# Pair products of a gated mixing layer: nine terms of each sum side by side, summed by VectorE alone

**Profile.** One profiled execution on the slowest core, in us unless ns is written; L12 is line 12 of the kernel. 1 busy time (PEld: TensorE's weight loads), 2 busy tenths in 40 slices (PEclk: granted clock), 3 DMA queues, 4 the chain that ended last, 5 costly groups with the idle time before them and its releaser, 6 DMA issues.

```text
span 128.3 us, 2277 instructions; the slowest of 8 cores (126.9 to 128.3 us)
## 1 busy us (share of the span) xinstructions
PE 113.2 (88%) x792; PEld 100.3 (78%) x792; DVE 94.8 (74%) x248; ACT 57.4 (45%) x147; POOL 58.3 (45%) x72
## 2 busy tenths in 40 slices
PE   6993998999999999999999999799068998999960
PEld 6882757799999999799898999689056787987950
DVE  0208594879866789898999856769978998766831
ACT  3100308807930698653372964967104253126600
POOL 0000344999695593439709890483943400101001
PEclk9999599988888999999999999999998699999999
DMA  3799969995689920003998100000000000000101
GB/s 91 93 283 419 318 249 300 225 298 206 142 277 341 346 92 0 0 5 137 268 321 301 40 0 0 0 5 5 0 0 0 0 0 0 5 0 0 41 0 41
DMA packets 8122, 15.55 MB, mean 121 GB/s; under 512 B 560, under 2 KB 4272, under 8 KB 8112
## 3 DMA queue, kind: packets, MB, share of 16 engines
q1 hardware_dynamic: 8112, 15.42, 38.6%
HBM read 15.16 MB, written 0.26 MB: 120 GB/s over the span
## 4 chain that ended last, share of the span: by engine, by line
PE 48%; DVE 18%; DMA 15%; issue 9%; ACT 4%; SPq 2%; POOL 1%; POOLq 0%; DVEq 0%; ACTq 0%
DMA gu_raw<-in_gu 9%; DMA consts<-in_consts 6%; DVE u L1023 5%; PE bank L368 5%; PE bank L398 5%; PE bank L370 4%; PE bank L369 4%; PE bank L464 3%; PE bank L424 3%; PE bank L366 3%; PE bank L465 2%; PE bank L525 2%; PE bank L526 2%; PE bank L605 2%; DVE bank L916 2%
## 5 line engine op out<-in xcount | busy, mean ns | idle before, releaser
L910 DVE TENSOR_TENSOR crossed<-bank,consts 128x512 f32<-128x512 f32 x16 | 11.0, 690 | 10.8 <-DMA consts<-in_consts 4.8
L1228 POOL TENSOR_TENSOR wq_lo<-wq_raw,wq_hi 128x1024 fp32r<-128x1024 f32 x3 | 7.1, 2378 | 17.1 <-ACT wq_hi L715 17.1
L732 ACT ACTIVATE prob<-prob,nmax 128x128 f32<-128x128 f32 x32 | 12.4, 391 | 4.4 <-DVE nmax L937 4.4
L1233 POOL TENSOR_TENSOR prob<-prob,rinv 128x512 f32<-128x512 f32 x8 | 9.2, 1154 | 11.3 <-DVE rinv L943 11.3
L916 DVE TENSOR_TENSOR bank<-bank,consts 128x512 f32<-128x512 f32 x16 | 11.2, 698 | 0.3
L926 DVE TENSOR_TENSOR rot<-bank,crossed 128x512 f32<-128x512 f32 x16 | 11.0, 689 | 0.4
L1243 POOL TENSOR_TENSOR kv<-ctxT 128x128 f32<-128x128 f32 (+7 forms) x32 | 10.5, 367 | 0.0
L398 PEld LDWEIGHTS bank<-rot 64*128 64x128 f32 x128 | 8.1, 195 | 2.6 <-DVE rot L926 1.4
L398 PE MATMUL bank<-rot 64*128 64x128 f32 x128 | 9.7, 293 | 0.5 <-DVE rot L926 0.5
L937 DVE CUSTOM_DVE_ANT_0 prob<-bank,consts 128x128 f32<-128x128 f32 x32 | 7.4, 286 | 3.7 <-PE bank L398 3.6
L1228 POOL TENSOR_TENSOR wv_lo<-wv_raw,wv_hi 128x1024 fp32r<-128x1024 f32 x3 | 7.3, 2437 | 4.7 <-ACT wv_hi L715 4.7
(11 more groups left out here) (129 smaller groups left out, 331.0 us busy)
## 6 DMA issues: line engine op xcount, KB each, us to landing
wv_raw<-in_w_v SPq DMA_DIRECT2D x4, 512.0 KB, 8.1
wo_raw<-in_w_o SPq DMA_DIRECT2D x4, 512.0 KB, 8.0
gu_raw<-in_gu SPq DMA_DIRECT2D x4, 512.0 KB, 10.4
wq_raw<-in_w_q SPq DMA_DIRECT2D x3, 512.0 KB, 6.3
wk_raw<-in_w_k SPq DMA_DIRECT2D x3, 512.0 KB, 4.9
toe<-in_toe SPq DMA_DIRECT2D x2, 640.0 KB, 7.0
toe<-in_toe SPq DMA_DIRECT2D x2, 384.0 KB, 9.5
down_raw<-in_down SPq DMA_DIRECT2D x1, 640.0 KB, 8.2
```

The source lines that it names most:

```text
L732: e = nc.scalar.activation(prob[i % 2][:, j], prob[i % 2][:, j], ACT.Exp, bias=nmax[i % 2][:, j:j + 1], scale=-1.0, accum_out=rsum[i % 2][ ...
L910: nc.vector.tensor_tensor(to, at, sines.unsqueeze(2).to_broadcast([P, 2, LOCAL, SEQ]), ALU.mult).then_inc(cross_set, 1)
L1228: nc.gpsimd.tensor_tensor(lo, raw, hi.bitcast(F32), ALU.subtract).then_inc(lo_set[name], 1)
```

**Timings so far.**

| what | before |
|---|---|
| median of 3 runs (lowest to highest) | 130.6 us (130.42 to 132.26) |
| the profiled execution's own time | 130.2 us |
| its span on the slowest core | 128.3 us |
| TensorE busy | 113.2 us (88%) |
| VectorE busy | 94.8 us (74%) |
| ScalarE busy | 57.4 us (45%) |
| GpSimd busy | 58.3 us (45%) |
| granted clock of TensorE, mean of that core | 0.951 |

**Reference program.**

```python
x = layernorm(x + attention(x))           # 16 heads of 128, 128 tokens, DIM 256
x = layernorm(x + xattn(ctx, ctx, x))     # the part that is changed
x = layernorm(x + ffn(x))                 # shared expert and top 2 of 8 experts

def xattn(k, v, q, ssm_kernel, D):        # SEQ rows, 256 columns  = SEQ positions; 128 features = 16 groups (GROUPS) of 8 (GDIM)
    kv  = einsum('bhil,bhjl->bijhl', k, v)
    y   = causal_convolution(kv, ssm_kernel)
    out = y + kv * D
    return einsum('bijhl,bhil->bjhl', out, q)
```

**Change tried.** The tile `z` gets the order (half, group, column, term): each sum's nine terms are nine consecutive floats. ScalarE's copy of x1 and the `upper` products then write floats that are 9 apart; the `last` and `lower` products write runs of consecutive floats and read x1 at a distance of 9. The products with the identity by which TensorE added x1 and two rows are gone; VectorE reduces nine terms in batch 1 too, and `u` is turned by transposes in both. In VectorE's order for batch 1 all `upper` products now come behind `set_h(0, 0)` and `last_products(1)`.

```diff
-ROWS_TURNED = (0, 2)
-UPPER_DONE = (1, 3)
-LOWER_DONE = (1, 3)
+UPPER_DONE = (1, 2)
+LOWER_DONE = (1, 2)
-    z = [Map(nc, at)(f"z{b}", [P, BLK, GDIM + 1, GROUPS, GDIM]) ...]
+    z = [Map(nc, at)(f"z{b}", [P, BLK, GROUPS, GDIM, GDIM + 1]) ...]
...
-            def put_x1_back(b):
-                pe.wait_ge(x1_set, b + 1)
-                clear_u_bank(b)
-                nc.tensor.matmul(ps_n[b][:, DIM:], ident, x1[b], start=True, stop=False)
-            def add_rows(b):
-                pe.wait_ge(upper, UPPER_DONE[b] - 1)
-                pe.wait_ge(lower, LOWER_DONE[b] - 1)
-                for r in range(ROWS_TURNED[b]):
-                    for k in range(BLK):
-                        row = z[b][:, k, r].rearrange("p g c -> p (g c)")
-                        nc.tensor.matmul(ps_n[b][:, DIM + k * P:DIM + (k + 1) * P], row, ident, start=False, stop=False)
             def turn_u(b):
-                    if ROWS_TURNED[b]:
-                        mm = nc.tensor.matmul(to, src, ident, start=False, stop=k == BLK - 1)
-                    else:
-                        mm = nc.tensor.transpose(to, src, ident)
+                    mm = nc.tensor.transpose(ps_n[b][:, DIM + k * P:DIM + (k + 1) * P], src, ident)
...
             turn_h(0, 0)
-            put_x1_back(1)
             gate_up(0, 3)
             turn_h(0, 1)
-            add_rows(1)
             turn_u(1)
...
-                nc.scalar.copy(z[b][:, :, GDIM], src).then_inc(x1_put, 1)
+                nc.scalar.copy(z[b][:, :, :, :, GDIM], src).then_inc(x1_put, 1)
...  upper_products (VectorE)
-                    src = z[b][:, :, GDIM, :, i:i + 1].to_broadcast([P, BLK, GROUPS, n])
-                    m = nc.vector.tensor_tensor(z[b][:, :, i, :, i:], yv[:, :, :, b, at:at + n], src, ALU.mult)
+                    src = z[b][:, :, :, i:i + 1, GDIM].to_broadcast([P, BLK, GROUPS, n])
+                    m = nc.vector.tensor_tensor(z[b][:, :, :, i:, i], yv[:, :, :, b, at:at + n], src, ALU.mult)
...  last_products (VectorE), and the same in lower_products (GpSimd)
-                    m = nc.vector.tensor_tensor(z[b][:, :, i + 1:GDIM, :, i].rearrange("p k j g -> p k g j"), yv[:, :, :, b, at:at + n],
-                                                z[b][:, :, GDIM, :, i + 1:], ALU.mult)
+                    m = nc.vector.tensor_tensor(z[b][:, :, :, i, i + 1:GDIM], yv[:, :, :, b, at:at + n], z[b][:, :, :, i + 1:, GDIM],
+                                                ALU.mult)
...  sum_products
-                src = z[b][:, :, ROWS_TURNED[b]:GDIM if ROWS_TURNED[b] else GDIM + 1].rearrange("p k i g c -> p k (g c) i")
+                src = z[b].rearrange("p k g c i -> p k (g c) i")
...  VectorE's order
             set_probs(0)
-            upper_products(1, 0, ROWS_TURNED[1])
             set_h(0, 0)
             last_products(1)
-            upper_products(1, ROWS_TURNED[1], GDIM)
+            upper_products(1, 0, GDIM)
...  GpSimd's order
-            lower_products(1, 0, 1)
-            lower_products(1, 1, POOL_COLUMNS)
+            lower_products(1, 0, POOL_COLUMNS)
```

More of the change, by code:

```diff
@@ L146, in program @@
     rot = keep("rot", [P, RING * 2 * HEAD_PAIRS, 2, LOCAL, SEQ])
-    z = [Map(nc, at)(f"z{b}", [P, BLK, GDIM + 1, GROUPS, GDIM]) for b, at in enumerate((kv_at, rot_at))]
+    z = [Map(nc, at)(f"z{b}", [P, BLK, GROUPS, GDIM, GDIM + 1]) for b, at in enumerate((kv_at, rot_at))]
     swp_at = keep.offset
@@ L485, in clear_u_bank, with turn_u @@
                     pe.wait_ge(o_lo, N)
-            def put_x1_back(b):
-                pe.wait_ge(x1_set, b + 1)
+            def turn_u(b):
                 clear_u_bank(b)
-                nc.tensor.matmul(ps_n[b][:, DIM:], ident, x1[b], start=True, stop=False)
-            def add_rows(b):
-                pe.wait_ge(upper, UPPER_DONE[b] - 1)
-                pe.wait_ge(lower, LOWER_DONE[b] - 1)
-                for r in range(ROWS_TURNED[b]):
-                    for k in range(BLK):
-                        row = z[b][:, k, r].rearrange("p g c -> p (g c)")
-                        nc.tensor.matmul(ps_n[b][:, DIM + k * P:DIM + (k + 1) * P], row, ident, start=False, stop=False)
-            def turn_u(b):
-                if not ROWS_TURNED[b]:
-                    clear_u_bank(b)
                 pe.wait_ge(u_set, b + 1)
@@ L508, in turn_u @@
                     src = u[b][:, k].rearrange("p g c -> p (g c)")
-                    to = ps_n[b][:, DIM + k * P:DIM + (k + 1) * P]
-                    if ROWS_TURNED[b]:
-                        mm = nc.tensor.matmul(to, src, ident, start=False, stop=k == BLK - 1)
-                    else:
-                        mm = nc.tensor.transpose(to, src, ident)
+                    mm = nc.tensor.transpose(ps_n[b][:, DIM + k * P:DIM + (k + 1) * P], src, ident)
                 mm.then_inc(u_turned, 1)
@@ L1258, in lower_products @@
                     at, n = pairs_from(i) + 1, GDIM - 1 - i
-                    m = nc.gpsimd.tensor_tensor(z[b][:, :, i + 1:GDIM, :, i].rearrange("p k j g -> p k g j"), yv[:, :, :, b, at:at + n],
-                                                z[b][:, :, GDIM, :, i + 1:], ALU.mult)
+                    m = nc.gpsimd.tensor_tensor(z[b][:, :, :, i, i + 1:GDIM], yv[:, :, :, b, at:at + n], z[b][:, :, :, i + 1:, GDIM],
+                                                ALU.mult)
                 m.then_inc(lower, 1)
```

**Outcome.** Run time went up by 4.8%.

The changed kernel takes 137.43 us (median of 4 runs, 136.51 to 138.38), the kernel before 131.43 us beside it: 1.048 times as long, 95% interval 1.032 to 1.064. Some executions of every kernel are of a slow kind (one die at a lower granted clock, or over 1.5% above the kernel's fastest); the medians here include them and the ratios leave them out (means of 131.09 us before and 137.44 after), so that a ratio need not be the quotient of two medians. The profiled execution took 138.38 us, its cores 130.6 to 136.6 us.

The account below looks back on a forecast made before the run. VectorE was taken to end last from the first sum to batch 1's second layer norm, with TensorE's expert products between the sums. Batch 0 -0.75 us and batch 1 +0.65 gave -0.1: 130.5 us, range 129.5 to 131.5.

Parts of the forecast that it names:

- The sums get shorter: First and second sum on VectorE: nine consecutive floats read at 1.04 to 1.1 ns each, 1.6 us less and 0.3 less.
- Batch 0 gains 0.75 us in all: Batch 0, all on the path: -1.6 for the sum, +0.75 for `upper` writes, +0.1 for ScalarE's copy, -0.75 us.
- Rows 0 and 1 of batch 1, moved behind the first expert's h, no longer fill VectorE's wait for ScalarE's first gate and cost 0.7 us: Batch 1, VectorE: products that filled its wait for ScalarE's first gate now stand behind it; 0.7 us returns to the path.
- 0.75 us for dearer writes in batch 1: Batch 1, VectorE's `upper` products: 1152 floats written 9 apart, at 0.68 ns more each, add 0.75 us.
- 1.25 us (0.7 + 0.75 - 0.2): Batch 1 before the second sum: lost filling 0.7, dearer writes 0.75, less 0.2 us idle before the last `h`.
- Taking the added rows from TensorE gives nothing: TensorE's added rows were done before `u` came, so their removal gives nothing.
- its sentence on the slower side: Strided write plus strided read add 0.75 us per batch, TensorE falls to half clock: near 133.4 us; over 2% slower 0.06.
- Two transposes save 0.3 us of four passes: Turn of `u` in batch 1 on TensorE: two transposes replace four passes, saving some 0.3 of 0.71 us.

**Why the prediction was wrong.**

The forecast was no change, 130.5 us (129.5 to 131.5) beside 130.6 us; measured were 137.4 us beside 131.4 us. The main cause is a collision between two engines, which the sum had no term for: in batch 0 two of VectorE's eight `upper` products (128 and 96 floats per partition) took 2484 and 2443 ns in place of about 0.3 us each, because two operations of GpSimd (2426 and 2386 ns, weights minus their high part, both operands in SBUF) ran at that time. With GpSimd made to wait until those products are done, and nothing else altered, they took 391 and 328 ns, the stretch from ScalarE's copy of x1 to the first sum fell by 4.2 us (from 9.97 to 5.74) and the kernel's loss from 4.8 to 1.4%. With the order of these two GpSimd operations swapped in the kernel before, so that the first starts earlier and meets VectorE's products, the old products with their consecutive writes (224 and 192 floats) stretched to 2569 and 2490 ns and that kernel lost 3.1%.

- **The sums get shorter: right.** 1.6 us in batch 0 and 0.3 in batch 1 were forecast for reading nine consecutive floats; measured 4.13 to 2.55 us and 2.83 to 2.55 us.
- **Batch 0 gains 0.75 us in all: this is the step that failed.** It took 0.75 us for dearer writes (its own 1152 floats at 0.68 ns are 0.78) and 0.1 for ScalarE's copy, and assumed that everything else would stay where it was. The stretch up to the sum grew by 5.5 us. 4.2 of it are the collision. The other 1.2 have three parts: ScalarE's copy took 626 in place of 372 ns; VectorE's products of 64, 32 and 256 floats ran beside GpSimd's own four, which had become slower (2.85 in place of 2.25 us), and took 889, 767 and 1068 ns in place of 724, 624 and 576; and the free products took up to 0.2 us more each. The trace of before held the warning twice: GpSimd's long operation began 0.3 us after the last product, and a product of 64 floats took 724 ns in batch 0, beside GpSimd, and 265 ns in batch 1, without it. The forecast moved VectorE by more than that margin and didn't ask what it would meet.
- **Rows 0 and 1 of batch 1, moved behind the first expert's h, no longer fill VectorE's wait for ScalarE's first gate and cost 0.7 us: right.** With the products of rows 0 and 1 put back ahead of the first expert's h, the stretch to the second sum fell by 0.7 us, from 5.09 to 4.41.
- **0.75 us for dearer writes in batch 1: too much.** With the order restored 0.1 to 0.25 us remain. One product alone does show the price (256 floats 657 in place of 412 ns, 0.96 ns a float), but the durations of products that follow each other overlap: eight of them add up to 3.55 us in the rows and fill 2.31 us of the timeline, against 2.46 and 1.96 before. The forecast added up durations where only the starts count. For the whole way to the second sum it had 1.25 us (0.7 + 0.75 - 0.2); measured were 0.9.
- **Taking the added rows from TensorE gives nothing: wrong in what it leaves behind.** They were off the path, but with them TensorE had 0.9 us more to do during the second sum (1.55 in place of 0.66 us). Without them six of eight cores went through the next products largely at half clock, 4.6 to 5.3 in place of 3.5 us. With useless products put back in the same place every core took 3.4 us, while with GpSimd made to wait and VectorE's order put back, but not these products, five of eight cores stayed at 4.7 to 4.9. The forecast had half clock only in its sentence on the slower side, and that sentence, too, ended at 133.4 us, 4 us short, for want of the collision.
- **`probs` of batch 0** took 0.4 us more, which the forecast left at nothing; VectorE's small operations there ran beside GpSimd's products, which had become slower. No run isolates this.
- **Two transposes save 0.3 us of four passes: half right.** The turn of `u` took 0.41 in place of 0.71 us, but at full clock the stretch behind the second sum is 3.39 in place of 3.53 us, 0.14 saved.

The Trainium skill, page "SBUF — State Buffer", section "Who interferes with whom", says that a VectorE instruction with two SBUF inputs contends with a GpSimd instruction that reads SBUF, and that the ports which the two engines share are an exclusive lock. The traces agree with that, product by product: 2484 ns beside an operation of 2426 ns, one product blocked for each operation, and the sum with one operand not at all (2555 beside it, 2553 ns without).

**What to carry to other kernels.**

Before an instruction with two SBUF operands on VectorE is made longer or later, look in the timeline at what GpSimd runs in the microseconds around it and how wide the gap is; the profile books the blocked time as busy, with 0.0 idle, so it shows only as one instruction that takes several times as long as its like. A wait that orders the two engines can be worth more than the change itself. Work that is taken from TensorE off the path can be what keeps its clock up until the next stretch that is on the path.

**What the runs showed of the hardware.**

- VectorE's reduce reads floats 512 bytes apart at 1.79 ns each and consecutive ones at 1.11. The Trainium skill, page "Advanced Engine Details and Errata", section "SBUF Cachelines", says that an access pattern has to come back to the same 16 bytes to keep full rate; the traces agree with that for reads (512 bytes apart) and for writes (36 bytes apart: 256 floats in 657 in place of 412 ns, of which a part may be the reading of x1, whose repeated values now lie 288 in place of 32 bytes apart; the two weren't told apart).
- ScalarE's copy of 256 floats from PSUM took 626 ns with writes 36 bytes apart and 372 ns with consecutive ones, 1.0 ns more for each float; GpSimd's product of 224 floats, now reading x1 36 bytes apart, took 949 ns in batch 0 and 788 in batch 1, against 746 and 685 when it wrote 512 bytes apart.
- Of two long GpSimd operations that stand back to back each held up one VectorE product: the first of them ended just behind the end of the first operation, and the next was held to the end of the second, in the changed kernel (128, then 96) and in the old layout (224, then 192).
- A VectorE operation with one operand in PSUM, the memory that TensorE writes, and one in SBUF (512 floats) was not stretched: it took 675 to 692 ns on all cores of both kernels, with GpSimd busy all through it (686 ns, core 1 after) or idle (680 ns).
- In the changed kernel the six cores that went through the products behind the second turn of `u` at a mean clock of 0.57 to 0.67 had idled 1.8 to 1.9 us ahead of the second turn of h and 1.5 to 1.9 us ahead of the turn of `u`; the two that stayed at 1.00 had idled 1.1 and 1.9 us. The other runs do not make a rule of it: with GpSimd made to wait, a core that idled 0.8 and 1.9 us was at 0.50, and with rows 0 and 1 first as well, a core that idled only 0.2 us ahead of the turn of h and then 1.9 us was at 0.65. All sixteen cores of the two runs with TensorE's products put back idled 1.0 us ahead of the turn of `u` and stayed at 1.00. What decides between cores that idle 1.9 us stays open.
